# Experts' numbers read earlier and another order of the down product in a recursive mixture, with three stores of h moved behind a barrier

**Profiler page.** The page is one execution under the profiler, slowest core; times in us unless marked ns, Lnnn a source line. Parts: engine busy times, 40 slices in busy tenths (PEclk is TensorE's granted clock), DMA queues, the critical chain, the costliest instruction groups (busy, mean ns, idle before and its releaser), DMA issues. The chain is left out here.

```text
span 2342.2 us, 48778 instructions
## 1 busy us (share of the span) xinstructions
PE 1985.2 (85%) x15564; PEld 1774.0 (76%) x15565; DVE 1463.3 (62%) x3350; ACT 1020.9 (44%) x2249; POOL 763.5 (33%) x586
## 2 busy tenths in 40 slices
PE   3048892299999998999999999999978895899898
PEld 2045482299999998999998999999965663789754
DVE  8985786157675774775765757757738775453322
ACT  1023363155555554555554555555543441453232
POOL 7001100404435523634453255246025000236133
PEclk9998995599999999999999999999989997899999
DMA  3003631212323322323232233233231000015232
GB/s 78 4 2 129 168 128 75 63 37 75 84 66 89 82 58 75 92 60 80 76 85 68 64 89 82 59 80 89 83 110 38 1 1 1 5 26 196 102 117 81
DMA packets 166152, 169.82 MB, mean 73 GB/s; under 512 B 72476, under 2 KB 149124, under 8 KB 164636
## 3 DMA queue, kind: packets, MB, share of 16 engines
q1 hardware_dynamic: 87260, 113.08, 15.6%
q0 software_dynamic: 78656, 53.66, 9.8%
HBM read 91.56 MB, written 75.65 MB: 71 GB/s over the span
## 5 line engine op out<-in xcount | busy, mean ns | idle before, releaser
L1215 PE MATMUL mo_ps<-mo_x_part,mo_staged 128*128 128x256 f32 x3840 | 497.8, 279 | 16.5 <-issue 9.0
L1331 ACT ACTIVATE mo_g<-mo_ps,mo_bias 128x256 f32<-128x256 f32 (+1 forms) x896 | 348.6, 440 | 313.3 <-PE mo_ps L1215 169.3
L1215 PEld LDWEIGHTS mo_ps<-mo_x_part,mo_staged 128*128 128x128 f32 x3840 | 466.9, 189 | 21.0 <-issue 14.3
L1241 PE MATMUL mo_ps<-mo_w_hi,mo_g_hi 128*128 x1536 | 451.6, 294 | 4.7 <-DVE mo_g_lo L1562 4.0
L1135 POOL DMA_INDIRECT mx_sorted<-h,mo_place x192 | 269.5, 1404 | 558.4 <-issue 451.4
L1241 PE MATMUL mo_ps<-mo_w_hi,mo_g_lo 128*128 x1536 | 434.2, 283 | 0.0
L1241 PE MATMUL mo_ps<-mo_w_lo,mo_g_hi 128*128 x1536 | 434.1, 283 | 0.0
L1339 ACT CAST mo_g_hi<-mo_g 128x512 fp32r<-128x512 f32 (+1 forms) x448 | 250.8, 560 | 284.4 <-PE mo_ps L1241 280.1
L1147 POOL DMA_INDIRECT mo_y_rows<-my_sorted,mo_place x168 | 253.4, 1508 | 282.6 <-issue 261.0
L1562 DVE TENSOR_TENSOR mo_g_lo<-mo_g,mo_g_hi 128x512 fp32r<-128x512 f32 (+1 forms) x448 | 272.4, 608 | 77.9 <-ACT mo_g_hi L1339 77.8
L1241 PEld LDWEIGHTS mo_ps<-mo_w_hi,mo_g_hi 128*128 128x128 f32 x1536 | 292.8, 191 | 9.2 <-issue 6.8
(11 more groups left out here) (413 smaller groups left out, 3479.8 us busy)
## 6 DMA issues: line engine op xcount, KB each, us to landing
mo_x<-mx_sorted SPq DMA_DIRECT2D x80, 256.0 KB, 3.2
my_sorted<-mo_y SPq DMA_DIRECT2D x80, 256.0 KB, 3.3
mo_w_lo<-in_mo_w_dram SPq DMA_DIRECT2D x4, 2048.0 KB, 18.0
mx_sorted<-la_zeros SPq DMA_DIRECT2D x2, 3072.0 KB, 15.2
x_sorted<-la_zeros SPq DMA_DIRECT2D x1, 4626.0 KB, 38.1
ex_x<-x_sorted SPq DMA_DIRECT2D x36, 128.5 KB, 2.2
h_sorted<-la_zeros SPq DMA_DIRECT2D x1, 4608.0 KB, 40.5
ex_h_rows<-h_sorted SPq DMA_DIRECT2D x36, 128.0 KB, 2.0
```

What stands on the lines that cost most here:

```text
L1215: mm = pe.matmul(ps[:, HID + p % 2, PAIR * c:PAIR * c + PAIR], staged[:, p % 2, part, a, 128 * c:128 * c + 128], x_part[:, s, xs, a, :], s ...
L1241: mm = pe.matmul(ps[:, y_bank(u, v), 0:D], gs[:, p % 2, at:at + WIN], w2[part][:, ds(e, 1), PIECE_F * p + c, :].rearrange("p o d -> p (o d)"),
L1331: out = nc.scalar.activation(g[:, p % 2, width * c:width * c + width], ps[:, HID + p % 2, at + width * c:at + width * c + width], ACT.Gelu ...
```

**Starting point.**

| | us |
|---|---|
| time, median of 3 (2342.75 to 2344.31) | 2343.01 |
| time of the profiled execution | 2344.04 |
| its span | 2342.2 |
| TensorE busy | 1985.2 (85%) |
| TensorE weight load busy | 1774.0 (76%) |
| VectorE busy | 1463.3 (62%) |
| ScalarE busy | 1020.9 (44%) |
| GpSimd busy | 763.5 (33%) |

**Computes.**

```
cur = layernorm(h)                      # 2664 rows of 256
for r in range(4):
    logits = cur @ Wg[r] + bg[r]        # 4 experts
    vals, idx = top_k(logits, 2)
    w = softmax(vals)
    cw = sum(one_hot(idx, 4) * w[..., None])
    hmid = gelu(einsum('nh,ehf->enf', cur, W1) + b1)   # 256 -> 1024
    y = einsum('enf,efh->enh', hmid, W2) + b2          # 1024 -> 256
    cur = cur + einsum('ne,enh->nh', cw, y)
h = h + cur
```

**Patch.** In the attention's block SyncE keeps the three stores of the first half of h and the four loads of weights; the three stores of the second half are issued by SyncE at the start of the mixture's block. In the mixture, TensorE reads the number of a paired unit's expert at its piece 1, and those of the four single-window units at piece 3 of the last four paired units, where before each was read after piece 2 of the unit ahead. In the down product the loop over the windows is now the innermost but one, so that one address of the weights serves all products that use it. The number of products is the same.

```diff
--- before.py
+++ after.py
@@ -639,11 +639,10 @@
                 sp.dma_start(w_room[:, at].bitcast(F32), io["mo_w"][:, at]).then_inc(w_loaded[n], 16)
 
             load_weights(0)
-            for n in range(NT // 4):
+            for n in range(GT // 4):
                 sp.wait_ge(h_ok, 4 * n + 4)
-                sp.dma_start(h_dram[:, 4 * n:4 * n + 4, :], h[:, 4 * n:4 * n + 4, :]).then_inc(h_stored[4 * n // GT], 16)
-                if n < WPARTS - 1:
-                    load_weights(n + 1)
+                sp.dma_start(h_dram[:, 4 * n:4 * n + 4, :], h[:, 4 * n:4 * n + 4, :]).then_inc(h_stored[0], 16)
+                load_weights(n + 1)
             sp.wait_ge(zeroed, 16 * len(to_zero))
 
         @block.gpsimd
@@ -935,6 +934,7 @@
 PIECES, PW = 4, FF // 4
 W1N, W2N = EXPERTS * KC * FF, EXPERTS * FT * D
 WPARTS, WSPLIT = 4, 8
+assert WPARTS == GT // 4 + 1
 TW = 444
 NP = T // TW // 2
 TC = TW // CHUNK
@@ -1076,6 +1076,8 @@
 
         @block.sync
         def _(sp):
+            for n in range(GT // 4, NT // 4):
+                sp.dma_start(h_dram[:, 4 * n:4 * n + 4, :], h[:, 4 * n:4 * n + 4, :]).then_inc(h_stored[1], 16)
             sp.dma_start(b1[:], io["mo_b1"]).then_inc(bias_loaded, 16)
             sp.dma_start(b2[:], io["mo_b2"].broadcast_to([WIN, EXPERTS, D])).then_inc(bias_loaded, 16)
 
@@ -1232,30 +1234,35 @@
             def down(u, p, q, e):
                 n = q * PIECES + p
                 pe.wait_ge(lo_ok, n + 3)
-                for v in range(windows_of(u)):
-                    if p == 0:
-                        pe.wait_ge(y_ok, q + 1 + v)
-                    for c in range(PIECE_F):
-                        at = WIN * (windows_of(u) * c + v)
-                        for part, gs in ((0, g_hi), (0, g_lo), (1, g_hi)):
-                            mm = pe.matmul(ps[:, y_bank(u, v), 0:D], gs[:, p % 2, at:at + WIN],
-                                           w2[part][:, ds(e, 1), PIECE_F * p + c, :].rearrange("p o d -> p (o d)"),
-                                           start=(p == 0 and c == 0 and part == 0 and gs is g_hi),
-                                           stop=(p == PIECES - 1 and c == PIECE_F - 1 and part == 1))
+                for c in range(PIECE_F):
+                    for part in range(2):
+                        w_f = w2[part][:, ds(e, 1), PIECE_F * p + c, :].rearrange("p o d -> p (o d)")
+                        for v in range(windows_of(u)):
+                            if p == 0 and c == 0 and part == 0:
+                                pe.wait_ge(y_ok, q + 1 + v)
+                            at = WIN * (windows_of(u) * c + v)
+                            for gs in (g_hi, g_lo)[:2 - part]:
+                                mm = pe.matmul(ps[:, y_bank(u, v), 0:D], gs[:, p % 2, at:at + WIN], w_f,
+                                               start=(p == 0 and c == 0 and part == 0 and gs is g_hi),
+                                               stop=(p == PIECES - 1 and c == PIECE_F - 1 and part == 1))
                 mm.then_inc(y_mult, 1)
 
             def phase(ph, grp, rnd):
                 ex, other = ph + 1, 1 - grp
-                e = expert(entry_of(grp, 0))
+                alone = []
                 for u in range(UNITS):
                     q, s = ph * UNITS + u, u % 2
                     for p in range(PIECES):
                         slot = PIECES * u + p
                         b = slot - TURN_AT
                         gating = rnd is not None and 0 <= b < 2 * GB
-                        hidden(u, p, ph, e)
-                        if p == 0 and u == 0 and not is_at(q, 0):
-                            e_before = expert(entry_of(grp, 0) - 1)
+                        hidden(u, p, ph, e if u >= PAIRED else None)
+                        if p == 0 and u == 0:
+                            e_before = None if is_at(q, 0) else expert(entry_of(grp, 0) - 1)
+                        if p == 1 and u < PAIRED:
+                            e = expert(entry_of(grp, u))
+                        if p == PIECES - 1 and PAIRED - (UNITS - PAIRED) <= u < PAIRED:
+                            alone.append(expert(entry_of(grp, PAIRED + len(alone))))
                         if p == 0 and u + 1 < UNITS:
                             turn_x(u + 1, 1 - s, q + 1, ph * (UNITS // 2) + (u + 1) // 2 + 1)
                         elif p == 0 and not is_last(ph):
@@ -1272,9 +1279,7 @@
                             down(u - 1 if u else UNITS - 1, p + 2, q - 1, e_before)
                         if u >= PAIRED:
                             turn_raw(u, p, ph)
-                        if p == 2:
-                            e_next = expert(entry_of(grp, u + 1)) if u + 1 < UNITS else None
-                    e_before, e = e, e_next
+                    e_before, e = e, alone[u + 1 - PAIRED] if PAIRED <= u + 1 < UNITS else None
 
             turn_rows(0, 0, 0)
             pe.wait_ge(loaded, 16 * 7)
```

**Effect.** New time over old: 0.9878, so faster.

The changed kernel takes 2315.17 us (median of 4 runs, 2313.46 to 2318.56), the kernel before in the same comparison 2343.66 us: a ratio of 0.9878, with a 95% interval of 0.9865 to 0.989. It is 28.5 us faster; 2310 us was predicted.

The account below looks back on a forecast made before the run. TensorE was taken to bound the mixture, and a chain through VectorE and GpSimd its start. From 2343 us, 13 for the stores and 20 for the experts' numbers were subtracted, giving 2310 us, range 2299 to 2324.

Parts of the forecast that it names:

- Experts' numbers: Mixture's single-window units: reads with nothing queued behind leave 24 gaps of about 0.9 us; moving them saves 20 us (12 to 30).
- the reads at the starts of phases: Mixture, where each phase begins: moving the experts' number reads there may give 2 us.
- Reads behind long products cost nothing: Mixture's paired units: the read of the expert's number hides behind twelve queued products.
- Stores: Attention's end: moving the last three stores of h behind the barrier starts the mixture earlier, saving 13 us (9 to 14).
- should have landed, or nearly: Mixture's start, at about 356 to 358 us: its first waits are for stores preceding the last weight part, expected nearly complete.
- Reused addresses give nothing visible: Mixture's body: TensorE is busy 487.7 of 500 us, set by its matmuls, so sharing addresses shows no gain.
- The down product's earlier wait for the bank: Down product, 80 paired units: eviction holding each by 0.5 us would cost 40 us, giving 2350 us; chance of slower 0.03.

**Why the prediction was right, and where it missed.**

The main cause of the measured 28.5 us is where TensorE reads the experts' numbers. With only the reads moved, and the old down product and the old stores, the kernel took 2322.8 us against 2345.2 us, 22.4 us less; the mixture's loop went from 1270.9 to 1248.9 us, and the idle time before the hidden products of the single-window units (128 rows of one expert each, the last four of the fourteen units of a phase) from 15.8 to 0.0 us. The stores gave the rest, 7 to 9.5 us of the 13 that were forecast for them.

- **Experts' numbers, 20 us forecast: right, 22.4 us measured.** The reading was that a read placed behind the two short transposes of a single-window unit finds nothing queued behind it and leaves TensorE idle, about 0.9 us in 24 places. In the two traces one such place went from 1.47 to 0.19 us between starts. The 24 places gave 20.4 us, and the reads at the starts of phases 3.3 us, where the prediction had 2 as a possibility: 23.7 us, against 21.6 us for the whole loop. (24 times 0.9 us is 21.6 and not the 20 that was written, and the 2 us did not go into the sum; with both the term would have been 23.6 us.) The cost is the read itself and not the use of its value: 32 unused reads put back behind transposes of the changed kernel made its loop 13.5 us longer, 10.3 us of it in the units that got them. Each exposed product started 0.45 to 0.63 us after the end of the read, and the read took 0.30 to 1.41 us. The Trainium skill (DMA: Bandwidth & Descriptors, section "Latency and other measured facts") gives about 600 ns as the floor of a `tensor_load`. Here the loads that make these reads are recorded at 294 ns at the least and a median of 308 to 314 ns, so the trace does not agree, and it decides.
- **Reads behind long products cost nothing: mostly right.** 80 unused reads behind down products cost 8.1 us, not 0. 64 of them cost 0.04 us each, about what two traces differ by, but the 8 in the last paired unit (256 rows, just ahead of the single-window ones) 0.4 us each. Six of these took 1.02 to 1.13 us where a read elsewhere mostly takes 0.3, longer than the twelve queued products cover.
- **Stores, 13 us forecast: the step that failed.** The prediction said that the stores of the first half "should have landed, or nearly" when the block starts. The block did start early, at 354.84 us where 356 to 358 was forecast, 15.0 us earlier than before (1.6 us of it from an earlier end of the attention), but the first rows had to wait 7.03 us for those stores. So the part is worth 7 us in the trace and 9.5 us in the times of the kernel with the stores alone (2335.7 against 2345.2 us). The cause of the wait is shown: a store of 111 partitions is carried by about three of the sixteen DMA engines (a share of 0.18 at 74 GB/s from 356 to 362 us). By that count, an estimate, each of the three has 148 KB of a 444 KB store to move, where a weight part of 2 MB gives each of sixteen 128 KB, and three stores stand in line between the weight parts. With the same stores made as 96 and 15 partitions the wait was gone, the first transposes came 3.4 us after the block's start and not 10.4, and the kernel was 33.3 us faster than before, not 28.5. The Trainium skill (DMA: Bandwidth & Descriptors, section "Why a DMA increments its semaphore by 16 and not by 1") says that a transfer uses the largest number of engines up to 16 that divides the slowest dimension of both its sides, which is 3 for 111 and 16 for 96. This case's traces agree: 0.18 of 16 engines is 2.9. The trace of before had shown the same backlog, as 20.27 us in which SyncE was held by issuing three stores and as a DMA share of 0.18 at 72 GB/s from 356 to 362 us. The prediction put the hold down to queued weight loads and did not ask whether the stores of the first half stood in the same line.
- **"Reused addresses give nothing visible": right.** The number of address operations is 896 in both kernels, and the new order alone made the kernel slower, 2350.3 against 2345.2 us (ratio 1.0008 to 1.0029).
- **The down product's earlier wait for the bank: named, and not in the sum.** The new order needs the second window's bank four products earlier, and the prediction named this as the way in which the change could have lost 40 us. The waits for the eviction went from 2.2 us in 7 to 12.8 us in 26 (weight loads and products counted both), and units 6 to 8 of a phase lost 3.9 us in all. That is a tenth of the price, since in most units the eviction was done in time.

The forecast of 2310 us was 5.2 us low: the stores brought 3.5 to 6 us less than their 13, the reads brought 2 more than their 20, and the new order of the down product, which stood in the sum with nothing, cost between 0.4 us (the loop of the changed kernel against the loop with the reads alone, less than two unchanged loops differ by) and 5.2 us (its own run). The three runs of single parts add up to 26.7 us (9.5 and 22.4 less 5.2), of the 28.5 measured. That the total came so near is in part luck: the reads gave more than their term and the stores less.

**What to carry to other kernels.**

A read of a number into a register can leave an engine idle whether or not the value is used: here the next product started about half a microsecond after the end of the read, and the read itself took 0.3 to 1.4 us. So put it where more work than that is already queued, and look for it where short instructions that wait for another engine stand just ahead. When a barrier is late because an engine is stuck issuing transfers, ask why they back up: here taking the last ones away moved the barrier by 15 us, and 7 us of the backlog came back as the next wait. Compare the DMA share with the bytes per second: a share of 0.18 meant that about three of sixteen engines carried stores of 111 partitions, and splitting these into 96 and 15 removed the wait.

**What the runs showed that was not expected.**

- SyncE was held 20.27 us by issuing three stores of 444 KB behind a backlog, up to 9.6 us for one of them, and 1.15 us for the same three once the earlier stores were spread.
- A read of an expert's number took 0.3 to 1.8 us by its own record, with a median of 0.31 us, and its length, the start of the next product about 0.5 us behind it and the work still queued at that moment give the cost of each: 32 reads behind transposes cost 0.9, 5.6, 3.8 and 0.0 us in units 10 to 13.
- The same read at the same place has another length in another kernel: in the last paired unit 0.3 to 0.4 us before, and 0.9 to 1.3 us in six of eight with the new order of the down product alone. What sets the length stays open.
